# The softmax multiply of layer 1 on GpSimd, and a new order of all steps

### What is the reference?

```python
def _L1_attn_ref(x, emb_weight, qkv_w, o_w):
    ...
    scores = jnp.einsum('bhqd,bhkd->bhqk', q, k) * scale + bias
    attn = jax.nn.softmax(scores, axis=-1)
    a = jnp.einsum('bhqk,bhkd->bhqd', attn, v)
    a = a.transpose(0, 2, 1, 3).reshape(B, S, N_HEAD * HEAD_DIM)
    return a @ o_w.T

x = _layernorm(x + _L0_attn_ref(x, ...), axis=-1)
x = _layernorm(x + _L0_ffn_ref(x, ...), axis=-1)
x = _layernorm(x + _L1_attn_ref(x, ...), axis=-1)
x = _layernorm(x + _L1_ffn_ref(x, ...), axis=-1)
```

### What was edited?

The two multiplies of each half of a D1 step leave VectorE's program and stand in GpSimd's, as the same tensor-scalar operation on the same slices; VectorE keeps the reciprocals. The table gets new places for all 490 steps; of its rows the ones around the D1 steps are shown here.

```diff
 TIMETABLE = {
...
-    "norm_attn0": (86, 90, 161, 162),
+        "norm_attn0": (83, 86, 155, 160),
...
-    "warm": (9, 10, 24, 25, 82, 89, 109, 110, 115, 133, 158, 159, 168, 169, 206, 207),
+        "warm": (5, 6, 21, 103, 104, 105, 127, 153, 154, 158, 166, 167, 200, 215, 222, 231),
...
-    "w1": (118, 149, 150, 181, 182, 204),
+        "w1": (65, 111, 149, 171, 174, 189),
...
-    "S1": (173, 178, 184, 193, 225, 236, 243, 251, 259, 263, 271, 282, 292, 301, 316, 326),
-    "E1": (185, 186, 205, 218, 234, 244, 250, 258, 264, 269, 270, 285, 297, 314, 315, 325),
-    "D1": (183, 190, 217, 231, 235, 248, 249, 261, 266, 273, 274, 291, 299, 317, 319, 330),
-    "T1": (189, 213, 226, 238, 241, 254, 257, 268, 281, 290, 295, 310, 313, 322, 327, 331),
-    "V1": (208, 227, 228, 245, 246, 260, 262, 272, 298, 300, 318, 320, 328, 329, 335, 336),
+        "S1": (172, 179, 183, 192, 225, 234, 242, 251, 259, 265, 273, 278, 293, 302, 315, 320),
+        "E1": (177, 184, 201, 220, 232, 241, 245, 255, 264, 268, 280, 287, 297, 311, 314, 325),
+        "D1": (182, 187, 214, 233, 236, 248, 250, 256, 266, 269, 284, 296, 299, 316, 319, 326),
+        "T1": (190, 203, 227, 239, 243, 252, 257, 260, 275, 281, 298, 308, 313, 322, 327, 332),
+        "V1": (219, 221, 235, 246, 247, 267, 270, 272, 305, 306, 317, 318, 330, 331, 337, 338),
...
@@ VectorE
                         dve.wait_ge(*exp1_ready.after(("E1", *at), par + 1))
                         dve.reciprocal(inv_sum[:, b, two], prob_sum[:, b, two]).then_inc(inverse1.sem, 1)
-                        dve.wait_ge(*inverse1.after(step, par + 1))
-                        for c in (2 * par, 2 * par + 1):
-                            part = e[:, b, c * SEQ:(c + 1) * SEQ]
-                            ins = dve.tensor_scalar(part, part, inv_sum[:, b, c:c + 1], None, ALU.mult)
-                        ins.then_inc(probs1.sem, 1)
@@ GpSimd
+                elif kind == "D1":
+                    b = shifted1.number[("S1", *at)] % BUFFERS
+                    for par in range(2):
+                        pool.wait_ge(*inverse1.after(step, par + 1))
+                        for c in (2 * par, 2 * par + 1):
+                            part = e[:, b, c * SEQ:(c + 1) * SEQ]
+                            ins = pool.tensor_scalar(part, part, inv_sum[:, b, c:c + 1], None, ALU.mult)
+                        ins.then_inc(probs1.sem, 1)
```

More of the change, by code:

```diff
@@ L151 @@
 TIMETABLE = {
-    "rms": (0, 7),
-    "scale": (1, 13),
-    "mem": (11, 34),
[16 rows of a table removed]
[L171 to L176, removed]
-    "warm": (9, 10, 24, 25, 82, 89, 109, 110, 115, 133, 158, 159, 168, 169, 206, 207),
-    "norm_ffn0": (156, 242),
-    "line": (57,),
[13 rows of a table removed]
[L193 to L198, removed]
[8 rows of a table removed]
+        "rms": (1, 11),
+        "scale": (2, 12),
+        "mem": (13, 32),
[16 rows of a table added]
+        "gate": (109, 110, 188, 193),
+        "upper": (112, 113, 191, 194),
+        "qh": (114, 116, 118, 120, 126, 131, 134, 137, 138, 142, 115, 117, 119, 124, 130, 132, 135, 143, 144, 145,
+         195, 197, 199, 205, 207, 209, 211, 213, 217, 223, 196, 198, 204, 206, 208, 210, 212, 224, 226, 230),
+        "hT": (147, 150, 229, 237),
+        "down": (151, 240),
+        "warm": (5, 6, 21, 103, 104, 105, 127, 153, 154, 158, 166, 167, 200, 215, 222, 231),
+        "norm_ffn0": (156, 244),
+        "line": (36,),
[13 rows of a table added]
+        "gates": (307, 364),
+        "route": (303, 304, 309, 310, 359, 362, 368, 369),
+        "combT": (321, 385),
+        "up": (328, 329, 340, 347, 351, 355, 358, 370, 371, 375, 379, 380, 387, 393, 394, 398, 406, 409, 410, 416,
+         423, 427, 432, 433, 442, 445, 448, 450, 456, 460, 466, 473, 478, 481),
+        "mix": (335, 336, 344, 352, 354, 357, 365, 372, 376, 378, 381, 383, 388, 397, 400, 404, 407, 411, 413, 419,
[8 rows of a table added]
 }
```

### Where does the old version spend its time?

One profiled execution on the slowest core, in us unless ns is written; L12 is line 12 of the kernel. 1 busy time (PEld: TensorE's weight loads), 2 busy tenths in 40 slices (PEclk: granted clock), 3 DMA queues, 4 the chain that ended last, 5 costly groups with the idle time before them and its releaser, 6 DMA issues.

```text
span 201.2 us, 5251 instructions; the slowest of 8 cores (199.5 to 201.2 us)
## 1 busy us (share of the span) xinstructions
PE 189.1 (94%) x1840; PEld 159.7 (79%) x1840; DVE 164.2 (82%) x581; ACT 144.2 (72%) x401; POOL 80.7 (40%) x110
## 2 busy tenths in 40 slices
PE   7858999999999989899998999999999999999991
PEld 6747887899679987667685967877675999999990
DVE  1459999898999679989999889898892598769863
ACT  3366776856797505899769899969999477756752
POOL 3069313592252341620001200743313756958740
PEclk9999999999999999999999999999999999999999
DMA  5898000899914942004000000170405900391000
GB/s 109 176 226 184 2 5 3 95 153 270 203 23 110 192 136 105 0 0 119 3 2 0 3 0 0 28 249 3 156 7 123 297 0 0 54 325 48 3 28 26
DMA packets 11258, 17.43 MB, mean 87 GB/s; under 512 B 1632, under 2 KB 8416, under 8 KB 11232
## 3 DMA queue, kind: packets, MB, share of 16 engines
q1 hardware_dynamic: 11232, 17.10, 35.6%
HBM read 16.27 MB, written 0.82 MB: 85 GB/s over the span
## 4 chain that ended last, share of the span: by engine, by line
PE 66%; DVE 13%; ACT 8%; DMA 4%; POOL 4%; issue 2%; SPq 1%; DVEq 0%; ACTq 0%; POOLq 0%
PE shared L742 6%; PE shared L608 5%; ACT e L1011 5%; PE outs L727 4%; PE shared L610 4%; PE shared L609 4%; PE scores L799 4%; DMA ident_x<-in_ident_x 4%; PE turned L709 4%; PE turned L815 3%; PE outs L834 3%; DVE e L1155 3%; PE scores L685 2%; PE shared L767 2%; DVE e L1167 2%; PE turned L897 2%
## 5 line engine op out<-in xcount | busy, mean ns | idle before, releaser
L1011 ACT ACTIVATE e<-e,neg_max 128x256 f32<-128x256 f32 x64 | 31.6, 505 | 0.0
L974 ACT ACTIVATE pT<-turned 128x512 f32<-128x512 f32 (+1 forms) x48 | 25.9, 592 | 3.5 <-PE turned L815 3.2
L1386 POOL TENSOR_TENSOR h_lo<-pT,h_hi 128x256 fp32r<-128x256 f32 x31 | 22.4, 740 | 7.9 <-ACT h_hi L1056 7.7
L1155 DVE CUSTOM_DVE_ANT_0 e<-scores,bias 128x256 f32<-128x256 f32 x64 | 23.3, 419 | 2.4 <-PE scores L799 2.3
L608 PE MATMUL shared<-xT_hi,w_hi 128*128 128x256 f32 x64 | 20.0, 312 | 2.2 <-ACT kT L957 1.7
L1167 DVE TENSOR_SCALAR e<-e,inv_sum 128x256 f32<-128x256 f32 x64 | 19.9, 353 | 1.1
L799 PE MATMUL scores<-kT,qT 64*128 64x256 f32 x128 | 18.1, 401 | 0.9 <-DVE neg_max L1155 0.9
L1361 POOL TENSOR_TENSOR experts_lo<-raw,experts_hi 128x384 fp32r<-128x384 f32 x9 | 8.8, 1010 | 24.4 <-ACT experts_hi L943 24.4
L609 PE MATMUL shared<-xT_lo,w_hi 128*128 128x256 f32 x64 | 18.0, 282 | 0.0
L610 PE MATMUL shared<-xT_hi,w_lo 128*128 128x256 f32 x64 | 18.0, 281 | 0.0
L1356 POOL TENSOR_TENSOR e<-e,inv_sum 128x320 f32<-128x320 f32 x16 | 11.1, 722 | 16.2 <-DVE inv_sum L1144 16.2
(11 more groups left out here) (219 smaller groups left out, 567.8 us busy)
## 6 DMA issues: line engine op xcount, KB each, us to landing
bias<-line_scratch SPq DMA_DIRECT2D x16, 192.0 KB, 6.2
raw<-in_w_qkv SPq DMA_DIRECT2D x10, 256.0 KB, 7.4
v<-comb_scratch SPq DMA_DIRECT2D x4, 512.0 KB, 6.8
qT<-comb_scratch SPq DMA_DIRECT2D x4, 512.0 KB, 10.1
raw<-in_experts SPq DMA_DIRECT2D x3, 576.0 KB, 3.7
raw<-in_experts SPq DMA_DIRECT2D x2, 768.0 KB, 4.3
w_out<-in_w_out SPq DMA_DIRECT2D x2, 512.0 KB, 4.7
raw<-in_w_qkv SPq DMA_DIRECT2D x4, 128.0 KB, 4.8
```

The costliest lines, as they stand in the source:

```text
L974: act.activation(pT[0:rows, b, part], turned[0:rows, part], ACT.Copy).then_inc(ready.sem, 1)
L1011: ins = act.activation(part, part, ACT.Exp, bias=neg_max[:, b, c:c + 1], scale=-1.0, accum_out=prob_sum[:, b, c:c + 1])
L1155: dve.tensor_tensor_reduce(e[:, b, c * SEQ:(c + 1) * SEQ], scores[:, par, qt * SEQ:(qt + 1) * SEQ], bias[:, half * HALF + 2 * pair + par, ...
L1386: pool.tensor_tensor(h_lo[:, g % RING, :], h[:, g % 3 * SEQ:(g % 3 + 1) * SEQ], h_hi[:, g % RING, :].bitcast(F32), ALU.subtract).then_inc( ...
```

### What were the times without the change?

| What | Value |
|---|---|
| Median of 3 runs | 205.02 us (203.93 to 205.34) |
| Span of the profiled execution | 201.2 us (cores: 199.5 to 201.2) |
| TensorE busy | 189.1 us, 94% |
| VectorE busy | 164.2 us, 82% |
| ScalarE busy | 144.2 us, 72% |
| GpSimd busy | 80.7 us, 40% |
| Granted TensorE clock | 1.00 on this core |

### What was expected?

Layer 1's attention was taken as bound by TensorE, busy almost throughout, with VectorE holding 13% of the chain. Of at most 4.0 us off the chain 2.5 was kept: 205.0 less 2.5 is 202.5 us, range 198.5 to 206.5 us.

### Faster or slower?

The edit cost 12.2% of the run time.

The changed kernel takes 230.33 us (median), against 205.02 us before: 12.2% longer, ratio 1.1222 with a 95% interval of 1.118 to 1.1263. The forecast was 202.5 us. The profiled execution has a span of 226.5 us, against 201.2 us.

What follows compares the result with a forecast made beforehand.

Steps and rivals of the forecast that it cites:

- The price of the operation: Probabilities' multiply on GpSimd, put near 500 ns, between its 295 ns copy and its 740 ns two-tensor operation.
- It fits: 64 multiplies add 32 us (19 to 47) to GpSimd, busy 4.25 us or less in each 10 us before 150 us.
- The gain from the relief of VectorE: Layer 1's attention: 19.9 us of multiplies leave VectorE; at most 4.0 us come off the chain, 2.5 us kept.
- The latency of the extra hop: Each half step gains one more hop between engines, about 0.3 us of latency, which three buffers should mostly hide.
- The new order: Start (about 20 us) and experts' stage keep their instructions; their new order was put at plus or minus 2 us, no sign.
- The way to the other side: GpSimd's multiply costs 740 ns or more behind its other work; transposes wait 0.3 us for 16 pairs, ending near 207.5 us.

### Why was the prediction wrong?

**The main cause.** The changed kernel is 25.3 us slower (230.33 against 205.02 us) because GpSimd takes 935 ns for a multiply that VectorE did in 353 ns, 64 times, in a stage that has no room for it. With the multiplies on GpSimd and the old order of the steps the kernel took 232.24 us; with the new order and the multiplies left on VectorE it took 204.84 us. So on the slowest core, which the time counts, the engine change alone makes the loss and the new order none. With the same multiply written as a two-tensor operation (613 ns by its median) it took 213.93 us, and with a quarter of the columns per multiply (443 ns, the other probabilities left undivided) 210.59 us.

**The price of the operation: this step failed.** The prediction put the multiply on GpSimd at 500 ns, between its copy of 128 elements (295 ns) and its two-tensor operation on 256 (740 ns). That took for granted that an operation with one tensor input costs no more than one with two. It cost 935 ns on average and 922 by its median, more than the two-tensor forms of the same width:

```profile
L1359 POOL TENSOR_SCALAR e<-e,inv_sum x64: 919/922/1403, 85.7 to 177.3; 128x256 f32<-128x256 f32 x64
```

(duration in ns: least, median, most; first and last start). The Trainium skill, on the page "GPSIMD Engine Reference", section "Engine selection", recommends VectorE for elementwise work and holds GpSimd's one-input operations to be roughly line-rate. The trace bears out the advice and does not bear out the rate: the same 128 x 256 multiply took 2.6 times as long on GpSimd as on VectorE (935 / 353).

**"It fits": this step failed with it, and can be checked by a sum of two rows.** Before the change GpSimd was busy for 18.07 us between 80 and 155 us, while TensorE was busy for 72.83 of these 75 us (the second and the sixth figure of this row of the kernel before):

```profile
80.00:155.00 75.00, 72.83 (x549) 54.43 (x545) 66.66 (x292) 68.10 (x217) 18.07 (x20) 1.00 0.15 43
```

With 58.5 us more GpSimd has 76.6 us of work in a stage of 75 us: it would be the limit even if it never waited. But it does wait, 18.7 us in all, for the inverse sums. The multiplies ran from 85.7 to about 178 us in place of 83.3 to 152 us. With the forecast 32 us there would have been 50 us of work, and the conclusion would have been sound.

**The gain from the relief of VectorE: this step failed too.** The chain of the kernel before had the multiplies at 2%, 4.0 us, and the prediction kept 2.5 us of it as a gain. In the run that comes nearest to a cheap GpSimd multiply (quarter width, and the other sequence's work ahead of it) VectorE has 145.8 us of work against 163.3 us with the multiplies on it, and the kernel takes 205.07 us against 204.84 us; over all cores the median span is 198.8 us in both, and on cores whose clock stayed at 0.993 or more 197.6 against 198.1 us. No gain of 2.5 us appears, although VectorE has 17.5 us less to do. TensorE was already busy for 10.00 and 9.44 us of the two stretches from 90 to 110 us before; that it had other work to do in what the chain names as VectorE's time is the likely reason, and was not shown apart. It can't be told apart here whether the relief was worth nothing or whether a small gain paid for the hop; their sum is half a microsecond or less.

**The latency of the extra hop: right for a short multiply.** The prediction had it mostly hidden by the three buffers. The run with quarter-width multiplies and the other sequence's work ahead of them keeps all 32 hops (two for each of 16 pairs) and ends at the time of the kernel before.

**The new order: right in the number, by luck in part.** It was put at plus or minus 2 us with no sign; alone it measured a ratio of 1.0011 (0.9971 to 1.0051). But this zero is a sum of two effects that the prediction did not name. Cores whose clock stayed at 0.993 or more were about 3 us faster with the new order (198.1 against 201.3 us). The others took 202.6 us, and the time counts the slowest core. In the profiled execution three cores were at 202.4 to 203.1 us; on each of them TensorE had stopped at about 40 us, in layer 0, for 2 to 3 us with nothing in the profile to wait for, and its clock fell behind the stop.

**The way to the other side: right in kind, far too small.** The prediction's strongest way to a slower kernel named a multiply of 740 ns or more with the transposes waiting, and made it 0.3 us for each of 16 pairs, 207.5 us. Two things were missing from it. The engine becomes full, so that delays add up and are not paid once per pair: twelve multiplies stood back to back for 10.83 us. And the queue also works the other way round. The prediction had the multiplies wait behind GpSimd's other work; the queueing loss that the runs took apart was other work behind the multiplies. The two operations that finish the second sequence's quantised input stood behind the first pair's four multiplies. GpSimd was idle for 2.32 us until the inverse sums came, multiplied for 3.63 us, and only then turned to them; TensorE, which needs them next in its own order, was idle for 5.25 us. With these two moved ahead on GpSimd alone the kernel took 223.61 us in place of 230.33 us, and with quarter-width multiplies 205.07 in place of 210.59 us. That is 6.7 or 5.5 us (3.8 or 5.1 us by the median span of all cores); the duration is worth the other 18.5 to 19.7 us (18.8 to 20.1 by that median).

**What came on top.** TensorE's busy time rose from 189.1 to 197.8 us with the same 1840 matmuls. After the idle 5.25 us the granted clock of the stretch from 90 to 100 us was 0.71, a mixture of its two levels of 1.2 and 2.4 GHz, and the projection matmuls there took 410 ns against 280 ns at other times. In the profiled execution every core of the changed kernel had a stretch at 0.83 or less between 80 and 100 us; with the two operations moved ahead all eight stood at 1.00 there. How much of the gain of that move is the clock was not measured apart. The profiled core of the changed kernel, the slowest of its eight (226.5 us; the others 221.1 to 223.1), also has a clock of 0.66 from 40 to 50 us, long before the first moved multiply, behind a stop in the scores of layer 0 like that of the new order alone. So part of what the slowest core shows belongs to the order; by the median span of all cores the multiplies on GpSimd cost 23.9 us in the new order (222.7 against 198.8 us).

### What carries over to other kernels?

Before work moves to another engine, add its full price there to what that engine already does in that stage, and compare the sum with the length of the stage; take the price from a row of the same operation and shape, since its neighbours (a copy, a two-tensor operation) did not bound it here. Where no such row exists, the price is the whole risk and belongs in the range.

An engine works in order, so look also at what stands behind the moved work: here two short operations of another sequence were delayed by four multiplies and by the wait ahead of these, and cost 4 to 7 us. And a share of the chain need not come back as a gain where TensorE is full beside it.

When the time counts the slowest of several cores, look at the other cores too: here an order that was 3 us shorter on most cores measured as no change.

### What did the runs show of the hardware?

- GpSimd's tensor-scalar multiply with a per-partition scalar, float32, 128 partitions: 922 ns for 256 columns and 443 ns for 64 (medians). From these two, (922 - 443) / 192 = 2.5 ns a column and about 283 ns besides.
- The two-tensor multiply with the scalar broadcast along the columns did the same in 613 ns for 256 columns. The form with formally more inputs was a third faster.
- The 922 ns are the operation's own price and not that of a conflict with VectorE: in the changed kernel 20 of the 64 multiplies ran while VectorE did nothing at all, and took 919 to 930 ns. What in GpSimd makes it so dear (the scalar read from memory, or the operation itself) was not tried.
- The two engines did slow each other in a few places. Two multiplies, from 104.10 and 105.25 us, took 1175 and 1403 ns while VectorE ran its two-tensor operations on 352 columns of `ffn_hidden`; in the run with the quarter multiplies the two beside them took 695 and 996 ns in place of 443. Together these two are 0.7 us of the 58.5 us:

```profile
104.10 4.36 POOL L1359 TENSOR_SCALAR e<-e,inv_sum 128x256 f32<-128x256 f32 x4 [6.97 <-DVE inv_sum L1163]
...
103.98 0.51 DVE L250 TENSOR_TENSOR ffn_hidden<-ffn_hidden,ffn_power 128x352 f32<-128x352 f32 x1
...
105.00 0.52 DVE L251 TENSOR_TENSOR ffn_hidden<-ffn_hidden,ffn_h_scale 128x352 f32<-128x352 f32 x1
105.43 0.52 DVE L248 TENSOR_TENSOR ffn_hidden<-ffn_hidden,ffn_power 128x352 f32<-128x352 f32 x1
```

- The other way round, two of VectorE's normalising operations (L1199, from 146.84 and 153.19 us) took 1029 and 1005 ns in place of 345 (median), each beside a GpSimd subtraction of 128 x 384. Both stand on the chain, 1.3 us more together. VectorE's bias operation kept its 420 ns (419 before) throughout. The link to the operation beside them is read from the times, and no run tried it.
